# The layer norm of a gated recurrence, moved from rows to columns with a centring product and a spread root, in one fused kernel on one core

## Chip, cores and metric

One core of one Trainium2 chip. The metric is the time of one execution in device microseconds, from one launch of the whole program; lower is better.

## What is computed

The input x is 16 sequences of 128 tokens with 128 features, in fp32. Two blocks follow each other, each with a residual connection. The first is a bidirectional gated recurrence of four layers whose weights are the same in both directions; the second is an attention with 16 heads followed by a mixture of four experts.

```python
def _mingru(x, Wz, bz, Wh, bh):                 # Wz = Wh = ctx[l], bz = bh = cond[l]
    z = sigmoid(x @ Wz.T + bz)
    h_tilde = tanh(x @ Wh.T + bh)
    a = clip(1.0 - z, 1e-8, 1.0 - 1e-8)
    return _linear_scan(a, z * h_tilde)         # along the 128 tokens
def _stack(x, Wz, bz, Wh, bh, gamma, beta):
    h = x
    for i in range(4):
        h_new = _mingru(h, Wz[i], bz[i], Wh[i], bh[i])
        if i > 0:
            h_new = h_new + h
        h = _layernorm(h_new, gamma, beta)      # over the 128 features
    return h
x = x + concat(stack(ln(x)), flip(stack(flip(ln(x))))) @ fusion_W.T + fusion_b
x = x + attention_and_experts(ln(x))
```

## The kernel before

The 2048 tokens are four chunks (groups) of 512. In the recurrence the features lie on the partitions and the 512 tokens of a chunk along the free axis. A *step* is one chunk in one direction: eight steps to a layer, even ones forward and odd ones backward, 32 in all, numbered n = 8l + k. The code of every engine is written out in an order made by hand; semaphores with counts join the engines. There is one instruction stream for each engine, so an instruction that waits holds what stands behind it on its engine.

A step goes round the engines so. `gate_in` (TensorE, L701; L696 in layer 0) multiplies the layer's weights with the 512 columns in fp32. `gates` (ScalarE) takes a sigmoid into `keep_buf` (L1046) and a tanh (L1048). `decay` (GpSimd, L463) clips the sigmoid. `inflow` (VectorE, L1278) makes the scan's input, and `scan` (VectorE, L1290) runs the recurrence over the 512 columns. In layer 0 both directions share the gates, so `gate_in`, `gates` and `inflow` run for even steps only.

Then comes the layer norm, which needs the tokens on the partitions. `to_rows` (TensorE, L714 and L718) turns four 128x128 tiles of the scan's output and, from layer 1 on, adds the turned residual in PSUM. `stats` (VectorE, L1296) runs four bn_stats. `layer_norm` (GpSimd, L478 to L496) makes the coefficients of a pair of steps in a chain of eight small operations, with a power of -1/2 (L488) in it. `norm` applies them, four instructions a step, on ScalarE (L1056) in three steps of four and on VectorE (L1308) in one. `to_cols` (TensorE, through the helper `turn`, L675) turns the tiles back, and `affine` (ScalarE, L1063) writes `h` with gamma and beta. `window` in each engine's program lays the order of a pair of steps down.

Ahead of the recurrence VectorE normalises all four chunks of x (L292, L330 to L355, L360), TensorE turns them and ScalarE copies them to `xT` (L1036). Behind it stands the front of the first group: `fusion` (TensorE, L771), `front_rows` (VectorE, L1394), a layer norm of its own on VectorE (class `Norm`, L330 to L360), `turn_xn`, `xn_cols` (L1108), `keys` (L783), `queries` (L787), and the key matrix with one head in four kept, four times over (`k_even`, L1514), after which the first scores (`maxima_of`, L818) can run. In the attention loop two half tiles of scores follow each other per tile: maxima on VectorE (L1414), a second product and an exponential. `coefficients` (GpSimd, L553 to L567) serves the layer norms of the later groups, and `ranks` (TensorE, L886 to L889) counts tokens for the experts. GpSimd's constants (L522 to L542), `add_bias` of x (L502) and the zeroing of `v_z` stand between the recurrence and the attention or in the attention loop. SP issues all the loads.

Of the kernel before, what the change touches and what calls it, by code (L numbers as in the profile page):

```python
# [46 lines left out]
P = 128  # L47
# [5 lines left out]
NE = 4  # L53
# [17 lines left out]
FRONT_NORM, FIRST_NORM = (None, 0, 1, 3), (2, 4, 5, 6)  # L71
# [6 lines left out]
def build(nc, x, ctx_w, cond, fusion_w, fusion_b, ln_gamma, ln_beta, wq, bq, wk, bk, wv, bv, wo, bo,  # L78
# [7 lines left out]
    with ExitStack() as stack:  # L86
# [21 lines left out]
        gate_wT = sb("gate_wT", [P, LAYERS, P + 2])  # L108
        fw_rows = sb("fw_rows", [P, 2, P])
# [17 lines left out]
        n_buf = early[:, 1, :].rearrange("p (i t c) -> p i t c", i=4, c=P)  # L127
# [6 lines left out]
        pair_st = sb("pair_st", [P, PAIRS, 8, 6])  # L134
        pair_co = sb("pair_co", [P, PAIRS, 2, 8])
        ln_sum = sb("ln_sum", [P, 8, 2])
        ln_tmp = sb("ln_tmp", [P, 4, 8])
        minus_half = sb("minus_half", [P, 8])
        neg_gamma, neg_beta = sb("neg_gamma", [P, 1]), sb("neg_beta", [P, 1])
# [108 lines left out]
        u_ready keep_r gated b_r decay s_ready rows_ready st_r ln_p coef n_dve n_act cols_ready h_ready dve1  # L248
# [121 lines left out]
        def rows_bank(k):  # L370
            return bank[2 + k % 4]

        cols_bank, b_bank = bank[6], bank[7]

        def norm_done(l, k):

            m = l * PAIRS + k // 2
            if k % 2 == 0 and m % 2 == 0:
                return "n_dve", m // 2 + 1
            return "n_act", m + 1 + (m + k % 2) // 2  # L380
# [5 lines left out]
        def _(sp):  # L386
            xr = x.rearrange("b s d -> s b d")
            r = 0
            for v in (cond[0:LAYERS, :], ln_gamma, ln_beta, bq, bk, ln1_g, ln1_b, bv,
                      b1.rearrange("e (c d) -> (e c) d", d=P)):  # L390
                v2 = v if len(v.shape) == 2 else v.rearrange("(o d) -> o d", o=1)
                if r == 0:
                    sp.dma_start(x_rows[:, 0:TPC, :], xr[:, 0:TPC, :]).then_inc(x_in[0], 16)
                    sp.dma_start(ctx_rows[:, :, :], ctx_w[0:LAYERS].rearrange("l h i -> h l i")).then_inc(s["ctx_in"], 16)
                sp.dma_start(vec_rows[r:r + v2.shape[0], :], v2).then_inc(s["vec_in"], 16)
                r += v2.shape[0]
            for c in range(1, NG):
                sp.dma_start(x_rows[:, TPC * c:TPC * (c + 1), :], xr[:, TPC * c:TPC * (c + 1), :]).then_inc(x_in[c], 16)
# [43 lines left out]
        def _(pool):  # L442
# [3 lines left out]
            for m in (ident[:, :], ident_bf[:, :]):  # L446
                pool.affine_select(out=m, in_=m, compare_op=ALU.not_equal, fill=1.0, base=0,
                                   pattern=[[-1, P]], channel_multiplier=1).then_inc(s["ident_done"], 1)
            pool.memset(blank[:, :], 1.0).then_inc(s["blank_r"], 1)
            pool.memset(minus_half[:, :], -0.5)  # L450
# [6 lines left out]
            def decay(l, k, dirs=1):  # L457
                n, i = l * STEPS + k, k % 4
                wait(pool, "keep_r", n + dirs)
                wait(pool, "s_ready", n - 2)  # L460
                for d in ((k % 2,) if dirs == 1 else (0, 1)):
# [4 lines left out]
            LN_LINKS = 8  # L466

            def layer_norm(l, j):
                m = l * PAIRS + j

                def after(i):
                    pool.wait_ge(s["ln_p"], LN_LINKS * m + i)

                slot = j % PAIRS
                mean_e, mean_o = pair_st[:, slot, :, 1], pair_st[:, slot, :, 4]
                diff, v, var4, r = (ln_tmp[:, i, :] for i in range(4))
                wait(pool, "st_r", m + 1)
                pool.tensor_tensor(diff, mean_e, mean_o, ALU.subtract).then_inc(s["ln_p"], 1)  # L478
# [1180 lines left out]
```

## Time and profile before

| what | us |
|---|---|
| time, median of 3 runs (lowest, highest) | 330.11 (327.94, 330.77) |
| the profiled execution: first to last instruction (span) | 324.6 |
| TensorE busy | 247.6 (76%) |
| VectorE busy | 244.1 (75%) |
| ScalarE busy | 187.5 (58%) |
| GpSimd busy | 166.3 (51%) |

The page of the profile gives the span of one execution and not that execution's own device time; the median of the runs is 5.5 us above the span, which holds the launch and the end of the program. In a timeline row, the first number is the start in us from the span's start, the second the length in us of the merged instructions, then engine, line, operation, output from input, and the count. TensorE's products are pipelined: an instruction's length holds its way through the array, so the pace is read from the starts. One fp32 product is two loads of weights (PEld) and two MATMULs in the trace; a turn is one of each. PEclk is the clock that TensorE was granted, as a share of its upper level.

### The profile page before, as it was taken

To read this page: it belongs to the slowest core of one execution; us is meant where nothing else is said; L and a number is where in the kernel's file an instruction comes from. 1 tells how busy PE (TensorE), PEld (TensorE's weight loads), DVE (VectorE), ACT (ScalarE), POOL (GpSimd) and SP (SyncE) were. 2 spreads that over 40 slices of the span, in tenths; PEclk is the share of its full clock that TensorE was granted. 3 is DMA by queue.
4 is the path that set the end of the run, shared out by engine and by line. 5 is a ranking of instruction groups with operands and counts; after the bars stand their busy time and mean duration, and the time that the engine had idled before them with its cause. 6 is when DMAs were issued, how large, how long until landed. Compare 5 with 4: busy or idle time off the path is not lost.

```text
span 324.6 us, 7284 instructions
## 1 busy us (share of the span) xinstructions
PE 247.6 (76%) x2319; PEld 167.3 (52%) x2319; DVE 244.1 (75%) x670; ACT 187.5 (58%) x408; POOL 166.3 (51%) x349
## 2 busy tenths in 40 slices
PE   1567658686687866688799999799899978579960
PEld 1234425455455546354455556455555768479860
DVE  4996879989879797477457577859988778728881
ACT  3224598898977996545664765555556433325410
POOL 2315567656755566612384157566143254735674
PEclk9996699999988999559999999999999997979995
DMA  4799950000000000000000000010015254446600
GB/s 143 206 333 336 336 154 2 1 0 2 0 0 1 4 0 2 0 0 0 2 2 0 6 2 1 6 64 2 2 71 163 68 159 124 150 115 197 178 25 22
DMA packets 22011, 23.37 MB, mean 72 GB/s; under 512 B 1841, under 2 KB 18638, under 8 KB 21974
## 3 DMA queue, kind: packets, MB, share of 16 engines
q1 hardware_dynamic: 20598, 19.72, 21.3%
q0 software_dynamic: 1376, 3.18, 2.8%
q8 instruction: 19, 0.31, 0.4%
q14 instruction: 18, 0.15, 0.2%
HBM read 10.80 MB, written 12.29 MB: 71 GB/s over the span
## 4 chain that ended last, share of the span: by engine, by line
PE 32%; DVE 31%; POOL 15%; issue 11%; SPq 3%; DMA 3%; ACT 3%; DVEq 1%; POOLq 1%; ACTq 0%
PE scores L818 7%; POOL ln_tmp L488 6%; PE bank L867 6%; DVE pair_st L1296 5%; DVE early L1290 5%; DVE mneg L1414 3%; PE bank L675 2%; PE scores L966 2%; PE scores L834 2%; DVE early L360 2%; DVE sums L1422 1%; PE scores L701 1%; PE bank L981 1%; PE bank L771 1%; PE scores L838 1%
## 5 line engine op out<-in xcount | busy, mean ns | idle before, releaser
L1414 DVE TENSOR_REDUCE mneg<-scores 128x8 bf16<-128x1024 f32 x32 | 38.9, 1219 | 27.7 <-PE scores L818 27.7
L1150 ACT ACTIVATE probs<-scores 128x1024 f32<-128x1024 f32 x32 | 33.0, 1030 | 29.6 <-PE scores L838 29.5
L1290 DVE TENSOR_TENSOR_SCAN early<-a_both,bank 128x512 f32<-128x512 f32 x32 | 38.8, 1212 | 4.7 <-issue 4.4
L463 POOL TENSOR_SCALAR a_both<-early 128x508 f32<-128x508 f32 x32 | 19.7, 614 | 33.1 <-ACT early L1046 29.2
L675 PE MATMUL bank<-ident,early 128*128 128x128 f32 x136 | 24.7, 313 | 8.1 <-DVE early L360 3.5
L714 PE MATMUL scores<-ident,early 128*128 128x128 f32 x64 | 15.9, 313 | 17.5 <-DVE early L1308 16.5
L590 POOL DMA_INDIRECT sorted_rows<-pay,place x16 | 16.2, 1011 | 21.4 <-DVE place L1472 17.9
L488 POOL TENSOR_TENSOR ln_tmp<-ln_tmp,minus_half 128x8 f32<-128x8 f32 x16 | 26.4, 1649 | 1.3
L1046 ACT ACTIVATE early<-scores,gate_wT 128x512 f32<-128x512 f32 x28 | 20.0, 713 | 9.1 <-PE scores L696 3.5
L1056 ACT ACTIVATE early<-bank,pair_co 128x128 f32<-128x128 f32 x64 | 24.4, 487 | 0.7 <-POOLq L496 0.7
L1220 ACT ACTIVATE h_fwd<-scores,b_at 128x128 f32<-128x128 f32 x47 | 14.2, 364 | 18.2 <-PE scores L966 18.2
L966 PE MATMUL scores<-h_bwd,w_of 128*128 128x128 f32 x152 | 22.5, 295 | 2.7 <-issue 1.4
L675 PEld LDWEIGHTS bank<-ident,early 128*128 128x128 f32 x136 | 18.2, 160 | 11.9 <-DVE early L360 4.1
L714 PEld LDWEIGHTS scores<-ident,early 128*128 128x128 f32 x64 | 9.9, 163 | 27.4 <-issue 27.4
L1278 DVE SCALAR_TENSOR_TENSOR bank<-early,scores 128x512 f32<-128x512 f32 x28 | 19.2, 687 | 6.3 <-ACT scores L1048 5.6
L981 PE MATMUL bank<-w_s,h_fwd 128*128 x152 | 22.1, 293 | 2.3 <-DVE h_fwd L1582 2.3
L714 PE MATMUL bank<-ident,early 128*128 128x128 f32 x64 | 14.6, 297 | 11.0 <-ACT early L1056 11.0
L966 PEld LDWEIGHTS scores<-h_bwd,w_of 128*128 128x128 f32 x152 | 19.8, 204 | 5.0 <-issue 5.0
L981 PEld LDWEIGHTS bank<-w_s,h_fwd 128*128 128x128 f32 x152 | 20.1, 206 | 3.4 <-issue 3.4
L714 PEld LDWEIGHTS bank<-ident,early 128*128 128x128 f32 x64 | 9.4, 152 | 22.3 <-issue 21.5
L818 PE MATMUL scores<-k_even,q_cols 32*128 32x512 f32 x64 | 18.5, 702 | 3.1 <-DVE mneg L1414 1.6
L1144 ACT ACTIVATE mnegT<-bank,row 128x128 bf16<-128x128 f32 x64 | 18.3, 376 | 3.7 <-PE bank L853 3.6
(240 smaller groups left out, 694.3 us busy)
## 6 DMA issues: line engine op xcount, KB each, us to landing
sorted_rows<-blank SPq DMA_DIRECT2D x1, 8710.0 KB, 32.7
w_of<-in_L_ffn_W_dram SPq DMA_DIRECT2D x19, 256.0 KB, 3.0
late<-sorted_rows SPq DMA_DIRECT2D x15, 130.0 KB, 2.4
x_rows<-in_x_dram SPq DMA_DIRECT2D x4, 256.0 KB, 3.2
w_s<-in_L_ffn_W_dram SPq DMA_DIRECT2D x4, 256.0 KB, 4.1
x_rows<-sorted_rows SPq DMA_DIRECT2D x4, 130.0 KB, 2.4
ctx_rows<-in_ctx_dram SPq DMA_DIRECT2D x1, 256.0 KB, 3.4
ctx_rows<-in_L_ffn_b_dram SPq DMA_DIRECT2D x1, 256.0 KB, 32.5
```

The costliest lines, as they stand in the source:

```text
L463: pool.tensor_scalar(a_buf[d][:, (k // 2) % 2, :, keep], tiles(keep_buf[:, i, :])[:, :, keep], CLAMP_HI, CLAMP_LO, ALU.min, ALU.max).then_ ...
L488: pool.tensor_tensor(r, v, minus_half[:, :], ALU.pow).then_inc(s["ln_p"], 1)
L675: return pe.transpose(dst, src, ident[0:n, 0:n])
L714: last = pe.matmul(dst, s_buf[:, k % 4, t * P:(t + 1) * P], ident[:, :], is_transpose=True, start=True, stop=(n < STEPS))
L818: last = pe.matmul(scores[:, max_at(n, h) + i, :], q_cols[rows, g % 2, at], k_own[g % 2][rows, t, :, :].rearrange("p j c -> p (j c)"), sta ...
L966: last = pe.matmul(hidden_half(i, c), w1_of[:, i % W1_BUFS, cols], xs[:, i % 4, :], start=True, stop=True)
L981: last = pe.matmul(dst, hidT[:, i % 2, c * P:(c + 1) * P], w2_s[:, bass.ds(at + c * P, P)], start=False, stop=(c == FC - 1))
L1046: act.activation(keep_buf[:, i, :], src, ACT.Sigmoid, bias=w[:, P + 1:P + 2], scale=-sign).then_inc(s["keep_r"], dirs)
L1056: last = act.activation(n_buf[:, k % 4, i, :], rows_bank(k)[:, i * P:(i + 1) * P], ACT.Identity, scale=pair_co[:, slot, 0, at + i:at + i + 1],
L1150: act.activation(probs[:, n % 2, :, :].rearrange("p (i h j) q -> p h i j q", i=2, j=4)[:, h], exp_banks, ACT.Exp, scale=SCALE).then_inc(s[ ...
L1290: dve.tensor_tensor_scan(out_s, a, b, 0.0, ALU.mult, ALU.add).then_inc(s["s_ready"], 1)
L1414: dve.tensor_reduce(mneg[:, n % 2, h::2, 0:4], high_banks if max_at(n, h) else low_banks, AX.X, ALU.max, negate=True).then_inc(s["mx_r"], 1)
```

## The change

- The layer norm stays with features on the partitions. `center` multiplies the scan's output by 1/128 - I (`ncen`), and `residual_in` the residual by gamma times (I - 1/128) (`cen_g`) into the same PSUM bank: both are fp32 products of 512 columns. `square` (ScalarE) writes the squares and the centred values. `variance` (TensorE) multiplies each of the four 128x128 tiles of squares, as weights, with one column of 1/128. `spare` (ScalarE) copies the 128x4 result with eps, `root` (GpSimd) raises it to -1/2. `spread` (TensorE) turns four broadcast columns of it, so that each token's root stands on all partitions, and `scale` (VectorE) multiplies centred values and roots into `h`.
- Gone are `to_rows`, `stats`, `layer_norm`, `norm`, `to_cols` and `affine`. Gamma and beta are folded into the gates' weights and biases, into `cen_g` and into the fusion.
- The order is by steps, and the gates run two steps ahead. x's chunks 1 to 3 go through the same centring (as steps -3 to -1); chunk 0 keeps its norm in rows.
- The first group's fusion, rows and statistics stand between the last scans, with `coefficients` on GpSimd in place of VectorE's chain. VectorE makes one head matrix of the first tile alone, and GpSimd the other three. ScalarE's load of the exponential's table stands in step 30.
- GpSimd's constants come ahead of the recurrence; `add_bias` and the zeroing of `v_z` go between its steps.
- ScalarE issues the loads of the gates' weights and of the vectors; SP issues x first.

Names and banks:

```diff
-FRONT_NORM, FIRST_NORM = (None, 0, 1, 3), (2, 4, 5, 6)
+FRONT_NORM, FIRST_NORM = (0, 1, 2, 4), (3, 5, 6, 7)
+AHEAD = 2
+XC = 3
+BEHIND = 3
+RING = 2
...
+        def cen_bank(n):
+            return bank[2 + n % RING]
+        def root_bank(n):
+            return bank[4 if n % 2 == 0 else 6]
```

GpSimd:

```diff
+            pool.tensor_scalar(cen[:, :], ident[:, :], 1.0, -1.0 / P, ALU.mult, ALU.add).then_inc(s["cen_r"], 1)
...
+            def root(n):
+                e = n + XC
+                pool.wait_ge(s["var_r"], e + 1)
+                wait(pool, "spread_p", e - 1)
+                pool.tensor_tensor(root_rows[:, e % 2, :], var_rows[:, e % 2, :], minus_half[:, 0:TPC],
+                                   ALU.pow).then_inc(s["root_r"], 1)
...
+            for m in range(NSTEP - 1):
...
+                    decay(m + AHEAD)
+                root(m - 1)
+                if m in (8, 12, 16, 20):
+                    add_bias((m - 8) // 4)
+                if m in (10, 14, 18, 22):
+                    zero_odd((m - 10) // 4)
...
+            coefficients(0, 0)
+            root(NSTEP - 2)
+            root(NSTEP - 1)
             pool.wait_ge(s["bc_in"], 16 * 4)
             skip_rows(0)
+            own_queries(0)
+            own_keys(0)
```

TensorE:

```diff
+            def residual_in(n):
+                wait(pe, "centred_r", n + XC - 1)
+                if n >= STEPS:
+                    pe.wait_ge(s["scaled"], n - STEPS + XC + 1)
+                    pe.matmul(cen_bank(n)[:, :], cen_g[:, :], h[n % 2][:, chunk_of(n)], start=True, stop=False)
+            def center(n):
...
+                pe.wait_ge(s["s_ready"], n + 1)
+                pe.matmul(cen_bank(n)[:, :], ncen[:, :], s_buf[:, n % 4, :], start=(n < STEPS), stop=True).then_inc(s["cen_p"], 1)
+            def variance(n):
+                e = n + XC
+                pe.wait_ge(s["sq_r"], e + 1)
+                wait(pe, "var_r", e)
+                for t in range(TPC):
+                    last = pe.matmul(var_bank[:, t:t + 1], squares[:, e % 2, t * P:(t + 1) * P], mean_col[:, :],
+                                     start=True, stop=True)
+                last.then_inc(s["var_p"], 1)
+            def spread(n):
+                e = n + XC
+                pe.wait_ge(s["root_r"], e + 1)
+                wait(pe, "scaled", e - 1)
+                dst = root_bank(n)
+                for t in range(TPC):
+                    last = turn(dst[:, t * P:(t + 1) * P], root_rows[:, e % 2, t:t + 1].to_broadcast([P, P]))
+                last.then_inc(s["spread_p"], 1)
...
+            def step(m):
+                if m + AHEAD < STEPS:
+                    if m % 2 == 0:
+                        gate_in(m + AHEAD)
+                elif m + AHEAD < NSTEP:
+                    gate_in(m + AHEAD)
+                if m == NSTEP - 2:
+                    pe.wait_ge(s["b_r"], NSTEP - 1)
+                    fusion(0, bank[0])
+                residual_in(m)
+                spread(m - 2)
+                if m == 3:
+                    prepare()
+                if m == 5:
+                    fusion_bias()
+                variance(m - 1)
+                center(m)
...
+            for m in range(NSTEP):
+                step(m)
+            spread(NSTEP - 2)
             turn_xn(0, bank[0])
+            variance(NSTEP - 1)
             pe.wait_ge(s["attw_in"], 64)
+            pe.wait_ge(s["centred_r"], NSTEP + XC - 1)
             keys(0, bank[2])
-            queries(0, bank[3])
+            queries(0, bank[1])
+            spread(NSTEP - 1)
```

ScalarE:

```diff
+                    act.dma_start(ctx_rows[:, :, :], ctx_w[0:LAYERS].rearrange("l h i -> h l i")).then_inc(s["ctx_in"], 16)
+                act.dma_start(vec_rows[r:r + v2.shape[0], :], v2).then_inc(s["vec_in"], 16)
...
+            def square(n):
...
+                src, bias = cen_bank(n)[:, :], 0.0 if n < STEPS else cbeta[:, :]
+                act.activation(squares[:, e % 2, :], src, ACT.Square, bias=bias).then_inc(s["sq_r"], 1)
+                act.activation(centred[:, e % 3, :], src, ACT.Identity, bias=bias).then_inc(s["centred_r"], 1)
+            def spare(n):
...
+                act.activation(var_rows[:, e % 2, :], var_bank[:, 0:TPC], ACT.Identity, bias=eps_col[:, :]).then_inc(s["var_r"], 1)
...
+            for m in range(NSTEP + 1):
+                square(m - 1)
+                n = m + AHEAD
+                gated = n < NSTEP and (n >= STEPS or n % 2 == 0)
+                if gated:
+                    keep_of(n)
+                spare(m - 1)
+                if gated:
+                    tanh_of(n)
+                if m == NSTEP - 2:
+                    act.activation(sums[:, 0:TPC], ident[:, 0:TPC], ACT.Exp)
...
```

VectorE:

```diff
+            def scale(n):
+                e = n + XC
+                dve.wait_ge(s["centred_r"], e + 1)
+                dve.wait_ge(s["spread_p"], e + 1)
+                dst = xT[:, (e + 1) * CHUNK:(e + 2) * CHUNK] if n < 0 else h[n % 2][:, chunk_of(n)]
+                last = dve.tensor_tensor(dst, centred[:, e % 3, :], root_bank(n)[:, :], ALU.mult)
+                last.then_inc(s["scaled"], 1)
+            for m in range(NSTEP - 1):
+                if m % 2 == 0 or m >= STEPS:
+                    inflow(m)
+                scale(m - BEHIND)
+                scan(m)
...
+            inflow(NSTEP - 1)
             front_rows(0, fused=bank[0])
-            front = Norm(ch, x1_tile)
-            window(LAYERS - 1, PAIRS + 1, scans=False, before_norm=lambda: front.finish(ch, xn_tile, "xn_r"))
+            SharedNorm(FRONT_NORM[0], 0, x1_tile)
+            scale(NSTEP - 1 - BEHIND)
+            scan(NSTEP - 1)
+            scale(NSTEP - 3)
+            dve.wait_ge(s["norm_co_r"], FRONT_NORM[0] + 1)
...
+            scale(NSTEP - 2)
...
-                last = dve.tensor_scalar(k_own[0][:, :, j, :], tiles(bank[2][:, :]), col(R_BK), own[:, j:j + 1],
+                last = dve.tensor_scalar(k_own[0][:, 0, j, :], bank[2][:, 0:P], col(R_BK), own[:, j:j + 1],
                                          ALU.add, ALU.mult)
```

## Rows read from the trace of the kernel before

**Rows 1.** The windows, all engines: busy us and counts, granted clock, DMA share, GB/s.

```profile
26.00:34.00 8.00, 5.11 (x12) 2.68 (x12) 5.55 (x16) 4.58 (x11) 4.21 (x10) 0.71 1.09 337
...
46.00:69.00 23.00, 16.48 (x103) 11.44 (x101) 21.37 (x51) 20.82 (x43) 14.99 (x37) 1.00 0.01 2
...
122.60:140.00 17.40, 10.91 (x52) 6.87 (x50) 11.06 (x42) 9.90 (x22) 10.43 (x40) 0.70 0.00 1
...
160.00:200.00 40.00, 39.81 (x565) 23.36 (x561) 25.58 (x36) 24.12 (x54) 21.10 (x37) 1.00 0.01 2
```

**Rows 2.** Timeline, VectorE: the inflow of steps 0, 8 and 31.

```profile
17.28 0.67 DVE L1278 SCALAR_TENSOR_TENSOR bank<-early,scores 128x512 f32<-128x512 f32 x1
...
43.51 0.70 DVE L1278 SCALAR_TENSOR_TENSOR bank<-early,scores 128x512 f32<-128x512 f32 x1 [1.23 <-ACT scores L1048]
...
120.65 0.68 DVE L1278 SCALAR_TENSOR_TENSOR bank<-early,scores 128x512 f32<-128x512 f32 x1
```

**Rows 3.** Timeline, TensorE: four turns, one gate product, the next turn.

```profile
76.01 0.60 PE L675 MATMUL bank<-ident,early 128*128 128x128 f32 x4
...
76.44 1.02 PE L701 MATMUL scores<-h_bwd,gate_wT 128*128 128x512 f32 x2
...
77.31 0.27 PE L714 MATMUL scores<-ident,early 128*128 128x128 f32 x1
```

**Rows 4.** Timeline, TensorE's weight loads: two products of 16 columns in a row.

```profile
230.27 0.30 PEld L886 LDWEIGHTS bank<-mask,low_tri 128*128 128x128 f32 x2 [0.20 <-DVE before L1459]
...
230.49 0.30 PEld L887 LDWEIGHTS bank<-before,ones_f 128*128 128x128 f32 x2
```

**Rows 5.** Timeline, TensorE: first of eight fusion products (128 columns), and the turn behind.

```profile
122.36 0.39 PE L771 MATMUL scores<-fwT,h_fwd 128*128 128x128 f32 x2
...
124.14 0.60 PE L675 MATMUL bank<-ident,early 128*128 128x128 f32 x4
```

**Rows 6.** Groups by line and form, 46 to 98 us: scan, sigmoid, clip.

```profile
L1290 DVE TENSOR_TENSOR_SCAN early<-a_both,bank 128x512 f32<-128x512 f32 x16 | 19.4, 1212 | 1.9 <-issue 1.7
...
L1046 ACT ACTIVATE early<-scores,gate_wT 128x512 f32<-128x512 f32 x16 | 11.5, 719 | 1.3 <-PE scores L701 0.9
...
L463 POOL TENSOR_SCALAR a_both<-early 128x508 f32<-128x508 f32 x16 | 9.8, 610 | 10.8 <-ACT early L1046 8.7 <-POOL pair_co L494 2.0
```

**Rows 7.** One line, GpSimd's power of 128x4: duration ns min/median/max.

```profile
L563 POOL TENSOR_TENSOR norm_tmp<-norm_tmp,minus_half x7: 1017/1039/1389, 154.9 to 265.0; 128x4 f32<-128x4 f32 x7
```

**Rows 8.** Timeline: group 1's rows, then first and last of eight coefficient operations.

```profile
152.04 0.68 DVE L1394 TENSOR_TENSOR x<-x_rows,bank 128x512 f32<-128x512 f32 x1
...
153.70 0.20 POOL L553 TENSOR_TENSOR norm_tmp<-norm_st 128x4 f32<-128x4 f32 x1 [5.81 <-DVE norm_st L1377]
...
156.14 0.20 POOL L567 TENSOR_TENSOR norm_co<-norm_sum,norm_tmp 128x4 f32<-128x4 f32 x1
```

**Rows 9.** Timeline, start: the first gate product, the norm of chunks 1 and 2.

```profile
10.46 2.04 PE L696 MATMUL scores<-early,gate_wT 128*128 128x512 f32 x2 [0.84 <-ACT early L1036]
...
12.62 3.95 DVE L360 TENSOR_SCALAR early<-x_rows,co 128x128 f32<-128x128 f32 x8
```

**Rows 10.** Timeline, ScalarE: zeroing of v_z in layer 0.

```profile
40.24 1.92 ACT L1096 ACTIVATE v_z<-ident 128x2048 f32<-128x2048 f32 x1
```

**Rows 11.** Timeline, tail: norm, head matrix, scores of half tiles 0-1 and 2.

```profile
131.88 1.11 DVE L360 TENSOR_SCALAR xn<-x,co 128x128 f32<-128x128 f32 x4
...
137.20 2.97 DVE L1514 TENSOR_SCALAR k_even<-scores,vec,own 128x512 f32<-128x512 f32 x4 [4.21 <-PE scores L783]
...
140.31 2.71 PE L818 MATMUL scores<-k_even,q_cols 32*128 32x512 f32 x8 [1.51 <-DVE k_even L1514]
...
146.67 1.15 PE L818 MATMUL scores<-k_even,q_cols 32*128 32x512 f32 x4
```

**Rows 12.** Timeline, ScalarE: the load of the exponential's table.

```profile
141.19 1.28 ACT L1168 ACT_TABLE_LOAD   x1
```

**Rows 13.** Timeline, GpSimd: the fusion's bias, added in the attention loop.

```profile
198.31 1.27 POOL L502 TENSOR_TENSOR x_rows<-x_rows,fb_bc 128x512 f32<-128x512 f32 x1
```

More of the change, by code:

```diff
@@ new lines, in prepare @@
+            def prepare():
+                pe.wait_ge(s["b_r"], 4)
+                pe.wait_ge(s["fw_in"], 16)
+                pe.matmul(bank[1][:, 4:5], cen[:, :], col(R_BETA), start=True, stop=True)
+                pe.matmul(bank[1][:, 0:LAYERS], vec_rows[0:LAYERS, :], ident[0:LAYERS, 0:LAYERS], start=True, stop=False)
+                for l in range(1, LAYERS):
+                    pe.matmul(bank[1][:, l:l + 1], gate_wT[:, l, 0:P], col(R_BETA), start=False, stop=(l == LAYERS - 1))
+                for a in range(2):
+                    last = turn(bank[1][:, (a + 1) * P:(a + 2) * P], fw_rows[:, a, :])
+                last.then_inc(s["prep_T"], 1)
@@ L677, in _, with fusion_bias @@
+            def fusion_bias():
+                pe.wait_ge(s["b_r"], 6)
+                pe.wait_ge(s["prep_cols"], 5)
+                pe.wait_ge(s["consts"], 1)
+                for a in range(2):
+                    last = pe.matmul(bank[0][:, 0:P], ones_f[:, :], fw_beta[:, a, :], start=(a == 0), stop=(a == 1))
+                last.then_inc(s["fb_p"], 1)
             pe.wait_ge(s["ident_done"], 4)
@@ new lines, in _ @@
+            pe.wait_ge(s["prep_cols"], 1)
+            raw_turn(3, bank[0])
+            pe.wait_ge(s["cen_r"], 5)
+            center(-3)
+            center(-2)
+            variance(-3)
+            pe.wait_ge(s["x_norm"], 1)
+            for t in range(TPC):
+                last = turn(bank[7][:, t * P:(t + 1) * P], x0_rows[:, t, :])
+            last.then_inc(s["x_rowsT"], 1)
+            pe.wait_ge(s["prep_cols"], 2)
+            gate_in(0)
+            spread(-3)
+            residual_in(-1)
@@ L1061, in affine @@
-            def affine(l, k):
-                wait(act, "cols_ready", l * STEPS + k + 1)
-                act.activation(h[k % 2][:, chunk_of(k)], cols_bank[:, :], ACT.Identity,
-                               scale=neg_gamma[:, :], bias=neg_beta[:, :]).then_inc(s["h_ready"], 1)
-            def window(l, j, first=0, last=PAIRS, layer0=False):
-                gates(l, 2 * j, layer0)
-                if first <= j - 3 < last:
-                    norm(l, 2 * j - 5)
-                    affine(l, 2 * j - 6)
-                if not layer0:
-                    gates(l, 2 * j + 1)
-                if first <= j - 2 < last and j % 2:
-                    norm(l, 2 * j - 4)
-                if first <= j - 3 < last:
-                    affine(l, 2 * j - 5)
@@ new lines, in _ @@
+            act.activation(gate_b[:, 0, 1:2], bank[6][:, R_COND:R_COND + 1], ACT.Identity, scale=-1.0).then_inc(s["prep_cols"], 1)
+            square(-3)
+            raw(3, bank[0])
+            square(-2)
+            act.wait_ge(s["cen_r"], 5)
+            spare(-3)
+            act.wait_ge(s["x_rowsT"], 1)
+            act.activation(xT[:, 0:CHUNK], bank[7][:, :], ACT.Identity).then_inc(s["x_cols"], 1)
+            act.wait_ge(s["prep_cols"], 2)
+            act.wait_ge(s["b1_r"], 3)
+            keep_of(0)
```

509 lines of the change are left out of this document (184 added, 325 removed).

## Prediction

> **What bounds the kernel now.** I read the busy time by stages first. In the recurrence, between 46 and 69 us, VectorE works 21.4 of 23 us and ScalarE 20.8, while TensorE has 16.5 and waits [rows 1]: the first two set the pace, and TensorE's wait costs nothing. Then I took the beat from one instruction that each step has once, the inflow on VectorE: step 8 at 43.51, step 31 at 120.65, so 77.1 us for 23 steps, 3.35 a step [rows 2]. Behind step 31 stands a tail until the attention runs: its third half tile of scores starts at 146.67 [rows 11], 26.0 us after that inflow, with the clock at 0.70 of its upper level in the middle of it [rows 1]. From 160 on TensorE is busy 39.8 of 40 us [rows 1], in work that the change leaves alone. So three lengths matter: start to step 8, steps 8 to 31, and the tail.
>
> **Steps 8 to 31.** The change takes statistics, norm and affine from VectorE and ScalarE and gives TensorE products in their place. Per step of layers 1 to 3 TensorE gets:
> - three fp32 products of 512 columns (gate, residual, centring). One holds TensorE from 76.44 to 77.31, 0.87 us at the upper level, loads hidden [rows 3]: 2.61.
> - four turns for the spread, 76.01 to 76.44: 0.43 [rows 3].
> - four variance products with 128x128 weights and one moving column. The trace has none with one column. The nearest are the rank products with 16 columns: each is two loads, and the next begins 0.22 us later [rows 4], no sooner than fusion's products of 128 columns (eight in 1.78 us, 0.22 each [rows 5]). Few columns save nothing, as the loads set the pace: 4 x 0.22 = 0.88. Bounds: 0.43, if they run at a turn's pace (one load's worth each), and 0.89 by fusion's pace.
>
> That is 3.92. I take 3.95, since the load of the product behind a variance has little to hide beneath. The spread's source is a broadcast column, which the trace doesn't show as weights; between a turn's pace and a full product's (0.89) I take the turn's. So a step lies between 3.5 and 4.4.
>
> The others need less: VectorE inflow 0.70 [rows 2], scan 1.21 [rows 6] and scale, which is new and taken as the group's row addition of the same shape, 0.68 [rows 8], 2.6 together; ScalarE four passes of 512 columns at 0.72 [rows 6] (square and copy are new there; less is possible, more isn't likely, as the tile is the same) and a small copy, 3.1; GpSimd clip 0.61 [rows 6] and power 1.04 [rows 7], 1.65. The new chain centre, square, variance, copy, power, spread crosses three engines but spans two steps: the spread of step m-2 follows its variance by three products, 2.6 us, and needs a small copy (as GpSimd's small ones, 0.20 [rows 8]), the power and three hand-overs that I estimate at 0.15 to 0.25 each: 1.8. It waits for nothing, nor does the scan, which is done some 2.7 us ahead of its centring. `add_bias` (1.27 [rows 13]) every fourth step fits into GpSimd's idle time. So TensorE, which waited, becomes the bound: 23 x 3.95 = 90.9 against 77.1, **+13.7** (bounds +3.4 and +24).
>
> The Trainium skill (TensorE: Matmul & The Clock Gate, Packing small matmuls — row/col tiling) says that weights load beside a running product only where the two use different row groups. By that every product here would pay its two loads of 0.11 as well, a step would be 5.0 us and the kernel near 370. The trace disagrees: fusion's products use all rows, have two loads and two streams each, and still pass in 0.22 [rows 5].
>
> **Start to step 8.** Before, the first inflow is at 17.28 [rows 2], held by VectorE's norm of chunks 1 and 2 (3.95 us from 12.62 [rows 9]), which goes. But TensorE now has, ahead of the first gate, twelve more turns of raw x, two centrings and a variance, at the lower level at first, where a product took 2.04 [rows 9]. I get the first inflow at 17 again (16.5 to 19). In layer 0 the eight steps hold centring, spread and variance (2.18 each, 17.4), three gates of this layer and two of the next (4.4) and the weights' preparation (nine small products and two turns, 1.8): 23.6 us. Two waits come on top. An odd step has neither gate nor residual, so only a centring (0.87) covers the 1.8 us chain of the root: 1 us in each of four. And ScalarE's own jobs (zeroing v_z, 1.92 [rows 10]; scaled weights) hold three squares by about 1. From step 0's gate at some 18.1 that is 30.7 us to step 8 at 48.8. Its own inflow comes about 2.8 ahead, since gates run two steps ahead: 46.0, before 43.5: **+2.5** (-1 to +8).
>
> **Tail.** Let T be the start of fusion in step 30. The inflow of step 31 runs at T+0.5. Fusion's eight products end at T+1.8 [rows 5], rows and statistics take 1.66 [rows 8]: T+3.7. The coefficients stand on GpSimd behind the root of step 29, which is done at T+5.65 (variance at T+4.0, copy, power); their eight operations last 2.64 [rows 8]: T+8.3. Norm 1.11 [rows 11], T+9.6; turn 0.43, T+10.5. ScalarE's copy of it stands behind step 31's variance copy (T+11.8): T+12.4. Keys and queries 0.87 each: T+14.3. The head matrix of one tile, a quarter of 2.97 [rows 11] and at most half of it, I take at 1.4; query copy 0.7; first scores at T+15.4. Two half tiles (2.71 before at the lower level [rows 11], half that at the upper), 0.4 of small products, 0.87 of values, and VectorE's two maxima with the queries' heads between them: third half tile at T+19.7, when GpSimd's heads of the other tiles are ready too. ScalarE's table load (1.28 [rows 12]) falls into step 30, where it delays one square by 0.9; that is in the sum. From inflow 31 it is 19.2 against 26.0: **-6.8** (-10 to -3). Part of it is time saved (head matrix, no half-clock keys), part is work moved under the last scans.
>
> GpSimd's `add_bias` leaves the attention loop (1.27 [rows 13]), but VectorE was in a maximum when it ended: nothing, at most -1.2. The loads moved to ScalarE's queue stand ahead of its first work, where it waits for them anyway; they are in the start's bounds.
>
> **Sum.** 2.5 + 13.7 - 6.8 = +9.4 on a span of 324.6, so 334. The median of the runs lies 5.5 above the span: 330.1 + 9.4 = 339.5.
>
> **Rivals.**
> 1. *The variance is cheap* (faster). If TensorE passes a one-column product at a turn's pace, a step is 3.5: 80.5 for the 23 (+3.4), the start about +0.4, the tail -7: 327. It decides from a step under 3.54 (2.5 + 23 x (step - 3.35) = 6.8). For it: so few columns to stream. Against: 16 columns cost what 128 do [rows 4, 5]. 10%. The Trainium skill (the same page, Back-to-back issue gap) gives products of up to 64 columns about 60 cycles, 25 ns: the variance would be 0.2, a step 3.27 and the kernel near 322; 0.22 for a pair of loads and streams [rows 4] is against it.
> 2. *TensorE stays at the lower level in layer 0.* Its 23.6 us of work would double, the waits (7) would vanish under it: +13 net of some, about 352. For it: 0.71 at 26 to 34 us before [rows 1]. Against: the layers behind ran at 1.00 with 16.5 of 23 busy [rows 1], and layer 0 gets that share now. 8%.
> 3. *The tail hides more.* If step 31's copy and root don't hold the front and the step is 3.75: 23 x 3.75 = 86.3 (+9.1), tail -10, start +1: 330, no change. 10%.
> 4. *The change doesn't do what it says*: if Square isn't in the table of sigmoid and tanh, each step pays two loads of 1.28 [rows 12], ScalarE 5.6 a step, near 380. 2%.
>
> **How the numbers follow.** The forecast, TensorE-bound at 3.8 to 4.1 a step, has 70% and spans 333 to 346 by itself. With rivals 2 and 3 in and 1 and 4 mostly out, 329 to 350. Slower or faster by over 1% is what a measurement of this kernel can tell: under 326.8 is part of rival 1 and unknown gains, 0.10; within, the rest of rivals 1 and 3 and the forecast's edge, 0.14; slower 0.76.
>
> **What would show it.** Right: inflow rows of layers 1 to 3 about 3.95 apart; TensorE nearly without a gap there at the upper level; VectorE and ScalarE waiting in each step; variance's eight loads 0.11 apart; inflow 31 near 137; third half tile 19 us behind it. Wrong: TensorE idle between steps while the spread waits for the power (then a chain binds); a beat near 3.3 (rival 1); turns at half pace after 20 us (rival 2); a table load in every step (rival 4).

## The result and the profile after

The changed kernel takes 343.3 us (median of 4 runs, 342.4 to 344.4) against 329.4 for the kernel before beside it: 1.044 times as long, interval 1.038 to 1.049. The profiled execution has a span of 340.6 us, 16.0 more than before. That run took 342.37, so launch and end are 1.8 us, and not the whole 5.5 by which the median of before lay above its span. So the profiled execution of before, 324.6, was some 3 us shorter than the median of its runs, and of the 16.0 us between the two profiles the medians show 13.9.

Windows of the changed kernel, all engines (columns as in [rows 1]):

```profile
26.00:34.00 8.00, 6.77 (x42) 5.15 (x41) 4.52 (x6) 4.17 (x13) 2.89 (x5) 0.93 1.09 335
50.00:73.00 23.00, 23.00 (x109) 14.31 (x108) 14.63 (x19) 15.41 (x30) 12.32 (x16) 1.00 0.00 1
140.00:145.00 5.00, 4.13 (x18) 2.06 (x16) 2.90 (x6) 3.70 (x8) 4.20 (x10) 1.00 0.00 0
145.00:150.00 5.00, 3.90 (x17) 3.66 (x18) 0.70 (x2) 1.37 (x4) 1.33 (x3) 0.54 0.01 2
160.00:170.00 10.00, 8.48 (x41) 4.76 (x39) 5.25 (x9) 3.42 (x10) 1.25 (x4) 0.70 0.00 0
```

In layers 1 to 3 TensorE is busy 23.00 of 23 us, VectorE 14.6 and ScalarE 15.4, where before it was TensorE that waited [rows 1]: the bound has changed engines. The granted clock is at the upper level there. In the tail, from 145 on, it falls, to 0.54 at first, so for most of that stretch to the lower of the two levels (1.2 and 2.4 GHz); in the 5 us ahead TensorE had been busy 4.13 at the upper one.

Timeline of VectorE, the inflow of steps 0, 8 and 31, to be held against [rows 2]:

```profile
17.75 0.70 DVE L1312 SCALAR_TENSOR_TENSOR bank<-early,scores 128x512 f32<-128x512 f32 x1 [7.92 <-ACT scores L1075]
...
46.67 0.70 DVE L1312 SCALAR_TENSOR_TENSOR bank<-early,scores 128x512 f32<-128x512 f32 x1 [0.58 <-ACT scores L1075]
...
136.25 0.70 DVE L1312 SCALAR_TENSOR_TENSOR bank<-early,scores 128x512 f32<-128x512 f32 x1
```

Start to step 8 is 3.2 us longer (46.67 against 43.51). Steps 8 to 31 take 89.58 us against 77.14: 12.4 more, 3.89 a step.

One step on TensorE (starts, not lengths, give the pace):

```profile
85.02 1.02 PE L690 MATMUL scores<-h_bwd,gate_wg 128*128 128x512 f32 x2
85.88 1.02 PE L698 MATMUL scores<-h_bwd,cen_g 128*128 128x512 f32 x2
86.73 0.60 PE L664 MATMUL bank<-ident,root_rows 128*128 128x128 f32 x4
87.17 0.95 PE L715 MATMUL bank<-mean_col,squares 128*128 128x1 f32 x8
87.98 1.11 PE L707 MATMUL scores<-early,ncen 128*128 128x512 f32 x2
88.92 1.02 PE L690 MATMUL scores<-h_fwd,gate_wg 128*128 128x512 f32 x2
```

Gate 0.86, residual 0.85, spread 0.44, variance 0.81, centre 0.94: 3.90, without a gap. The centre is 0.08 above the gate: behind the variance its load is not hidden.

The tail on TensorE: keys, queries, first scores, third half tile, first of group 1's eight fusion products, the next scores:

```profile
149.34 2.04 PE L813 MATMUL scores<-xnT,wk_s 128*128 128x512 f32 x2 [0.93 <-ACT xnT L1156]
151.18 1.56 PE L817 MATMUL scores<-xnT,wq_s 128*128 128x512 f32 x2
153.52 1.70 PE L850 MATMUL scores<-k_even,q_cols 32*128 32x512 f32 x8 [0.34 <-ACT q_cols L1166]
...
159.64 2.08 PE L850 MATMUL scores<-k_even,q_cols 32*128 32x512 f32 x4
161.65 0.80 PE L801 MATMUL bank<-fwT,h_fwd 128*128 128x128 f32 x2
...
165.36 0.95 PE L850 MATMUL scores<-k_even,q_cols 32*128 32x512 f32 x2
```

The third half tile comes 23.4 us behind the inflow of step 31, against 26.0 before [rows 2, 11]: 2.6 us gained. But the next scores follow 5.7 us behind it, where before they followed 3.05 us behind (two rows of the kernel before):

```profile
146.67 1.15 PE L818 MATMUL scores<-k_even,q_cols 32*128 32x512 f32 x4
...
149.72 0.70 PE L818 MATMUL scores<-k_even,q_cols 32*128 32x512 f32 x2
```

That gives 2.7 us back. The account of the two profiles: 3.2 + 12.4 - 2.6 + 2.7 = 15.7 of the 16.0.

### The profile page after: what moved, and what is told of

Its sections match the earlier page's. It is cut to its first block, busy times and chain, and to the rows that moved or that the text cites. A ratio compares the mean times of both kernels' runs of the same rounds, so it can differ in the third digit from the quotient of the medians.

```text
span 340.6 us, 7525 instructions
## 1 busy us (share of the span) xinstructions
PE 295.4 (87%) x2519; PEld 196.2 (58%) x2519; DVE 218.3 (64%) x480; ACT 181.4 (53%) x389; POOL 162.0 (48%) x279
## 3 DMA queue, kind: packets, MB, share of 16 engines
q1 hardware_dynamic: 20016, 19.45, 20.1%
## 4 chain that ended last, share of the span: by engine, by line
PE 63%; DVE 16%; issue 6%; POOL 3%; DMA 3%; ACT 3%; DVEq 1%; ACTq 1%; POOLq 0%; SPq 0%
PE scores L707 9%; PE bank L715 8%; PE scores L850 8%; PE bank L899 6%; PE scores L698 6%; PE scores L690 6%; PE bank L664 5%; DVE mneg L1397 3%; PE bank L801 2%; DVE h_fwd L1566 2%; PE scores L866 2%; DMA vec_rows<-in_L_ffn_b_dram 1%; PE scores L682 1%; PE scores L870 1%; DVE h_bwd L1575 1%
## 5 line engine op out<-in xcount | busy, mean ns | idle before, releaser
L475 POOL TENSOR_TENSOR root_rows<-var_rows,minus_half 128x4 f32<-128x4 f32 x35 | 35.6, 1018 | 42.4 <-ACT var_rows L1092 41.8
L715 PEld LDWEIGHTS bank<-mean_col,squares 128*128 128x128 f32 x280 | 35.3, 197 | 2.4 <-ACT squares L1084 1.8
L707 PE MATMUL scores<-early,ncen 128*128 128x512 f32 x64 | 36.3, 650 | 0.0
L715 PE MATMUL bank<-mean_col,squares 128*128 128x1 f32 x280 | 34.5, 244 | 0.8 <-ACT squares L1084 0.8
L664 PEld LDWEIGHTS bank<-ident,root_rows 128*128 128x128 f32 x140 | 17.1, 139 | 25.1 <-issue 17.8
L1092 ACT ACTIVATE var_rows<-bank,eps_col 128x4 f32<-128x4 f32 x35 | 9.2, 264 | 39.5 <-PE bank L715 39.4
L664 PE MATMUL bank<-ident,root_rows 128*128 128x128 f32 x140 | 21.4, 276 | 4.5 <-ACT centred L1085 2.4
L1333 DVE TENSOR_TENSOR h_fwd<-centred,bank 128x512 f32<-128x512 f32 x16 | 11.0, 686 | 21.4 <-PE bank L664 21.4
L1333 DVE TENSOR_TENSOR h_bwd<-centred,bank 128x512 f32<-128x512 f32 x16 | 11.0, 687 | 17.7 <-PE bank L664 17.7
L1069 ACT ACTIVATE early<-scores,gate_b 128x512 f32<-128x512 f32 x28 | 19.3, 688 | 2.4 <-PE scores L682 2.1
```

Of the source, the lines that this page charges most:

```text
L475: pool.tensor_tensor(root_rows[:, e % 2, :], var_rows[:, e % 2, :], minus_half[:, 0:TPC], ALU.pow).then_inc(s["root_r"], 1)
L664: return pe.transpose(dst, src, ident[0:n, 0:n])
L707: pe.matmul(cen_bank(n)[:, :], ncen[:, :], s_buf[:, n % 4, :], start=(n < STEPS), stop=True).then_inc(s["cen_p"], 1)
L715: last = pe.matmul(var_bank[:, t:t + 1], squares[:, e % 2, t * P:(t + 1) * P], mean_col[:, :], start=True, stop=True)
L1333: last = dve.tensor_tensor(dst, centred[:, e % 3, :], root_bank(n)[:, :], ALU.mult)
```

## The experiments

**Is TensorE's sum of products the step?** The residual product of layers 1 to 3 was left out (the layer's input is then not added), and in a second kernel issued twice.

```diff
-                    pe.matmul(cen_bank(n)[:, :], cen_g[:, :], h[n % 2][:, chunk_of(n)], start=True, stop=False)
...
-                pe.matmul(cen_bank(n)[:, :], ncen[:, :], s_buf[:, n % 4, :], start=(n < STEPS), stop=True).then_inc(s["cen_p"], 1)
+                pe.matmul(cen_bank(n)[:, :], ncen[:, :], s_buf[:, n % 4, :], start=True, stop=True).then_inc(s["cen_p"], 1)
```

```diff
-                    pe.matmul(cen_bank(n)[:, :], cen_g[:, :], h[n % 2][:, chunk_of(n)], start=True, stop=False)
+                    pe.matmul(cen_bank(n)[:, :], cen_g[:, :], h[n % 2][:, chunk_of(n)], start=True, stop=True)
+                    pe.matmul(cen_bank(n)[:, :], cen_g[:, :], h[n % 2][:, chunk_of(n)], start=True, stop=False)
```

> The residual's centring product is left out in layers 1 to 3, so the residual connection is missing from what is computed; nothing else changes. Theory (TensorE's products set the step): a step falls by one product of 0.86 us, from 3.91 to 3.05, 23 steps by 20 us, and the run to about 323. Rival (the chain centre, square, variance, power, spread or the exchange between engines sets the step and TensorE only looks full): the step stays at 3.8 to 3.9 and the run near 342.

> The residual's centring product is made twice in layers 1 to 3, the second over the first, so the result is that of the changed kernel. Theory (TensorE's products set the step): 3.91 + 0.86 = 4.77 a step, 23 steps by 20 us more, the run near 363. Rival (a chain with slack on TensorE): less than half of that.

Without it: 324.7 us (0.991 of before, 0.983 to 0.999). Twice: 364.8 (one run). The inflow of steps 8 and 31 on VectorE, first without, then twice:

```profile
47.73 0.70 DVE L1311 SCALAR_TENSOR_TENSOR bank<-early,scores 128x512 f32<-128x512 f32 x1 [0.58 <-ACT scores L1074]
...
120.64 0.70 DVE L1311 SCALAR_TENSOR_TENSOR bank<-early,scores 128x512 f32<-128x512 f32 x1
```
```profile
50.78 0.69 DVE L1313 SCALAR_TENSOR_TENSOR bank<-early,scores 128x512 f32<-128x512 f32 x1 [0.58 <-ACT scores L1076]
...
159.25 0.70 DVE L1313 SCALAR_TENSOR_TENSOR bank<-early,scores 128x512 f32<-128x512 f32 x1
```

From the inflow of step 9 on (51.35 and 54.40; 50.29 in the changed kernel) that is 3.15 a step without and 4.77 twice, against 3.91. A product of 0.86 us put in moves each step by 0.86: in the changed kernel the sum is the step. Taken out, it moves the step by 0.76 only. The steps then alternate between 3.07, about TensorE's sum of 3.05, and 3.25: in every other one the spread starts 1.04 us behind the gate in place of 0.85. In both it starts 0.25 behind the end of its root (76.78 and 77.03 in one of the longer), where in the changed kernel the root ends 1.1 ahead of the spread (85.62 and 86.73). So without the product the chain through the root seems to begin to bind; that is read from the rows and was not tested. TensorE's busy time, 22.93 of 23 us without the product, does not show these waits.

**The clock in the tail.** Five products of 384 columns that nothing reads were put into TensorE's waits:

```diff
+            def filler(times=1):
+                for _ in range(times):
+                    pe.matmul(bank[7][:, P:4 * P], ident[:, :], gate_wg[:, :, :].rearrange("p l c -> p (l c)"),
+                              start=True, stop=True)
...
+            filler()
             spread(NSTEP - 2)
             turn_xn(0, bank[0])
             variance(NSTEP - 1)
+            filler()
...
                     values(0, bank[5])
+                    filler(3)
```

> Five products of 384 columns that nobody reads (0.64 us each at the upper level) are put where TensorE waits in the tail: one behind the last centring, one behind step 31's variance, three behind the first values. Theory (the tail's saving went to the clock, which falls to the lower level in these waits): the granted clock stays at 1.00 from 140 to 170, keys take 1.0 instead of 2.0, fusion of group 1 1.8 instead of 3.7, and the run is 4 to 6 us shorter than the changed kernel, near 338. Rival (the tail is a chain of hand-overs, and the clock is only a companion): the run is within 1 us of the changed kernel or longer.

In the profiled run the clock is 1.00 from 140 to 170, the span 334.6. Timeline of TensorE in this kernel, the same rows of the tail:

```profile
148.41 1.10 PE L813 MATMUL scores<-xnT,wk_s 128*128 128x512 f32 x2 [0.18 <-ACT xnT L1164]
...
157.21 1.13 PE L850 MATMUL scores<-k_even,q_cols 32*128 32x512 f32 x4
158.27 0.49 PE L801 MATMUL bank<-fwT,h_fwd 128*128 128x128 f32 x2
...
160.25 0.70 PE L850 MATMUL scores<-k_even,q_cols 32*128 32x512 f32 x2
```

Keys 1.10 for 2.04, the third half tile 20.5 us behind inflow 31 (136.69), and the next scores 3.04 behind that, as before the change. But the four runs spread: 336.3 and 338.1 at a mean clock of 0.974 and 0.965, 343.0 and 343.4 at 0.946 and 0.945 (median 340.6, ratio 1.042, 1.033 to 1.052). The median gained little, and only one of the runs has a profile to say where the clock stood.

So the changed kernel was timed once more as it was, beside other runs:

> The changed kernel as it is, once more, on the chip of the other runs of this call. If the granted clock in the stretch after the last inflow is what spreads the times, the runs lie between 336 (upper level through the tail) and 344 us, and the time goes with the mean clock of the run; if the tail's clock always falls at the same place, all lie at 342 to 344.

340.7 (338.5 to 342.6, ratio 1.039, 1.034 to 1.045), and here the profiled run, span 336.8, has its keys at the upper level with the same wait of 0.93 us ahead:

```profile
148.27 1.10 PE L813 MATMUL scores<-xnT,wk_s 128*128 128x512 f32 x2 [0.93 <-ACT xnT L1156]
...
157.13 2.07 PE L850 MATMUL scores<-k_even,q_cols 32*128 32x512 f32 x4
```

The third half tile is 20.6 behind inflow 31 (136.55). Group 1's fusion ran at half pace again (159.13 to 162.84). The four times go with the mean clock: 338.5 and 339.0 at 0.961 and 0.964, 342.4 and 342.6 at 0.938. So the fall ahead of the keys comes in one of the two profiles of this kernel and not in the other (2.8 us); where the clock fell in the runs without a profile is not shown.

The tail is not the only place where it falls: the first eight steps are the same in nine profiles of this study (the changed kernel's and those of its variants with fp32 squares). From inflow 0 to inflow 8 they take 28.8 to 28.9 us in four, with a granted clock of 0.79 to 0.86 from 34 to 42 us, and 30.5 to 31.8 in five, with 0.50 to 0.71.

Group 1's fusion ran at half pace in all nine profiles of the changed kernel and its variants without the unread products (six of its eight products in the one with the delayed heads below), and at full pace in the three with them. As a median, filling the tail is not told from not filling it on this kernel.

**Is the last variance, ahead of the keys, what costs?** Step 31's variance was moved behind keys and queries, its copy, spread and scale accordingly.

```diff
-            variance(NSTEP - 1)
             pe.wait_ge(s["attw_in"], 64)
             pe.wait_ge(s["centred_r"], NSTEP + XC - 1)
             keys(0, bank[2])
             queries(0, bank[1])
-            spread(NSTEP - 1)
+            variance(NSTEP - 1)
```

> Step 31's variance, its copy and spread are moved behind the keys and queries of the first group, on TensorE, ScalarE and VectorE; the work is the same. Theory (the front's column copy stood behind the variance copy on ScalarE, and the keys behind the variance on TensorE): keys start about 1.6 us sooner after the turn, scores about 2, the run is near 341. Rival (the front is held by the norm's coefficients and the clock alone): no change, 343.

344.2 (339.3 to 345.0, ratio 1.046): nothing gained. The keys took 1.10 at 148.01, 10.8 us behind inflow 31 (137.22), where the profile above with the same clock has 11.7: 0.9 us sooner of the 1.6 expected. But the third half tile then waited for GpSimd's heads of the keys and came 20.7 behind the inflow, as there (20.6):

```profile
157.95 1.77 PE L850 MATMUL scores<-k_even,q_cols 32*128 32x512 f32 x4 [1.29 <-POOL k_even L587]
```

And the clock fell behind the keys. Windows of this kernel:

```profile
155.00:160.00 5.00, 2.26 (x6) 0.74 (x7) 3.01 (x7) 1.75 (x8) 4.13 (x7) 0.83 0.00 0
160.00:170.00 10.00, 7.79 (x41) 4.93 (x44) 4.89 (x8) 3.19 (x6) 1.54 (x6) 0.67 0.00 0
170.00:200.00 30.00, 29.03 (x378) 16.11 (x372) 15.57 (x20) 17.76 (x39) 12.20 (x22) 0.85 0.01 2
```

**What is the front's place between the last scans worth?** It was put back behind step 31's scan; the last two scales and step 31's variance and spread then stand ahead of its norm and turns.

```diff
-                if m == NSTEP - 2:
-                    pe.wait_ge(s["b_r"], NSTEP - 1)
-                    fusion(0, bank[0])
...
+            pe.wait_ge(s["b_r"], NSTEP)
+            fusion(0, bank[0])
             spread(NSTEP - 2)
-            turn_xn(0, bank[0])
             variance(NSTEP - 1)
+            spread(NSTEP - 1)
+            turn_xn(0, bank[0])
...
-            coefficients(0, 0)
             root(NSTEP - 2)
             root(NSTEP - 1)
+            coefficients(0, 0)
```

> The changed kernel with the first group's front (fusion, rows, statistics, coefficients, norm) moved behind step 31's scan, its coefficients behind the last two roots on GpSimd. Steps 8 to 31 as they were (3.9 us). Theory that the place of the front between the last scans is worth what it takes out of the chain: rows and statistics 1.66 and coefficients 2.6 us come after the scan, keys start 14 to 16 us behind inflow 31 in place of 11.7 to 13.1, the third half tile 23 to 25 in place of 20.6 to 23.4, and the time is 342 to 346 us. Rival, that the coefficients hold up step 30's root on GpSimd by as much as they gain: keys 12 to 13.5 us behind inflow 31, the time that of the changed kernel, 339 to 343 us.

348.8 (347.2 to 350.1, ratio 1.062, 1.055 to 1.069). Its TensorE, with inflow 31 at 137.93, then VectorE's norm and what GpSimd did beside it:

```profile
153.38 1.12 PE L664 MATMUL scores<-ident,xn 128*128 128x128 f32 x4 [4.07 <-DVE xn L1388]
155.27 2.05 PE L810 MATMUL scores<-xnT,wk_s 128*128 128x512 f32 x2 [0.78 <-ACT xnT L1155]
...
165.63 2.08 PE L847 MATMUL scores<-k_even,q_cols 32*128 32x512 f32 x4
```
```profile
151.26 2.06 DVE L1388 TENSOR_SCALAR xn<-x,norm_co 128x128 f32<-128x128 f32 x4 [1.16 <-POOLq L556]
```
```profile
151.42 1.30 POOL L568 TENSOR_TENSOR pay<-x,b2ln_bc 128x512 f32<-128x512 f32 x1 [0.24 <-POOL norm_co L554]
```

Keys 17.3 us behind the inflow, the third half tile 27.7. That is 4.3 us of the trace against the changed kernel's profile, whose keys ran at the same level; 0.95 of it is the norm, 2.06 for 1.11, which now runs beside an addition of GpSimd's. Without that the place is worth some 3.4, still more than expected. The medians lie 5.5 to 8 apart, but in this profile the start is 1.7 us longer too (inflow 8 at 48.35). TensorE's wait of 4.07 shows what is no longer covered. The rival, that the coefficients ahead of step 30's root eat the gain, falls.

**Where do 1.5 us behind the first scores go?** The forecast had 4.3 us from the first scores to the third half tile, with VectorE's two maxima and the queries' heads between them; the second maximum ended 5.8 us behind the first scores. In the changed kernel the queries' heads on VectorE run beside GpSimd's:

```profile
155.84 2.33 DVE L1504 TENSOR_SCALAR q_even<-q_cols,own 128x128 f32<-128x128 f32 x4
```
```profile
153.57 2.28 POOL L587 TENSOR_SCALAR q_even<-q_cols,own 128x384 f32<-128x384 f32 x4 [2.54 <-ACT q_cols L1166]
155.83 2.27 POOL L587 TENSOR_SCALAR k_even<-k_cols,own 128x384 f32<-128x384 f32 x4
```

GpSimd's were held back until the two maxima:

```diff
+            pool.wait_ge(s["mx_r"], 2)
             own_queries(0)
             own_keys(0)
```

> The changed kernel with GpSimd's head matrices of the first group held back until VectorE has done the first two maxima. In the changed kernel VectorE's four head operations on the queries took 2.33 us while GpSimd built its own heads, and the same four on the keys 1.36 us when GpSimd didn't work. Theory that the two engines hinder each other: VectorE's queries take 1.3 to 1.5 us now and the second maximum ends 0.9 us sooner behind the first scores. Rival, that the queries' four cost 2.33 by their source (SBUF, not PSUM): 2.33 still. The third half tile needs GpSimd's key heads, which come 4.5 us behind the second maximum, so the time is 2 to 4 us longer than the changed kernel's in both.

344.8 (one run). VectorE's row in it:

```profile
155.46 0.87 DVE L1505 TENSOR_SCALAR q_even<-q_cols,own 128x128 f32<-128x128 f32 x4
```

0.87 in place of 2.33: VectorE is held up by 1.46 us beside GpSimd. GpSimd is not: its heads take 2.28 and 2.27 here as well. The second maximum ends 4.3 us behind the first scores in place of 5.8. The rival, that the source in SBUF costs 2.33, falls. (The delayed heads cost it back: TensorE waits 4.32 us for them.)

**The price of the variance.** Squares and the column of 1/128 in bfloat16; each square is rounded, nothing else.

```diff
-        squares = sb("squares", [P, 2, CHUNK])
+        squares = sb("squares", [P, 2, CHUNK], BF16)
-        mean_col, eps_col, cbeta = (sb(n, [P, 1]) for n in ("mean_col", "eps_col", "cbeta"))
+        mean_col = sb("mean_col", [P, 1], BF16)
+        eps_col, cbeta = (sb(n, [P, 1]) for n in ("eps_col", "cbeta"))
```

> The squares and the column of 1/128 are written in bfloat16 (each square is rounded to 8 bits, 1/128 is exact), nothing else changes. Theory that the variance products cost by their two passes of load and stream (0.80 us for four): one pass is 0.40 us, the step of TensorE falls from 3.90 to 3.50 us and 23 steps save 9 us: some 334 us, inflow 31 at 127. Rival, that the four cost by a fixed time each whatever the type: 3.9 us a step still, some 343 us. Between: 0.6 us for four, some 338 us.

322.3 (321.7 to 322.8), 0.981 of before (0.977 to 0.986): twice the gain expected. Its TensorE:

```profile
87.11 0.60 PE L665 MATMUL bank<-ident,root_rows 128*128 128x128 f32 x4
87.54 0.24 PE L716 MATMUL bank<-mean_col,squares 128*128 128x1 bf16 x4
87.65 1.10 PE L708 MATMUL scores<-early,ncen 128*128 128x512 f32 x2
88.59 0.59 PE L691 MATMUL scores<-h_bwd,gate_wg 128*128 128x512 f32 x1
```

The four products take 0.11 us in place of 0.81, and the step 3.20. Half the passes explain a half, not this: a pass of load and stream takes 0.10 in fp32 (eight) and 0.03 in bfloat16 (four).

With the unread products as well:

> The bfloat16 squares together with the five unread products in TensorE's waits of the tail. If the two add up: 9 us from the steps and 3 to 6 us from the tail's clock, 328 to 331 us. If the clock falls elsewhere for it: 334 us or more, as the squares alone.

318.6 (316.9 to 321.7), 0.969 of before (0.965 to 0.973); the interval lies below that of the squares alone. The tail: inflow 31 at 119.14, third half tile at 137.54, 18.4 behind it (20.1 without the fill), the next scores 3.04 later. On this kernel the fill does pay.

**The residual on VectorE.**

```diff
+                first.then_inc(s["scan_r"], 1)
+                dve.wait_ge(s["scan_r"], n - STEPS + 1)
+                dve.wait_ge(s["scaled"], n - STEPS + XC + 1)
+                dve.scalar_tensor_tensor(out=s_buf[:, k % 4, :], in0=h[d][:, chunk_of(n)], scalar=col(R_GAMMA),
+                                         in1=s_buf[:, k % 4, :], op0=ALU.mult, op1=ALU.subtract).then_inc(s["s_ready"], 1)
```

> In layers 1 to 3 the residual product (0.86 us of TensorE in each step) is replaced by one VectorE operation on SBUF after each scan (gamma x h minus the scan, then one product with I-1/128). TensorE is left with 3.05 us a step (as in the run without the product: 3.17), VectorE has scan 1.21, inflow 0.70, scale 0.62 and the new 0.6 to 0.75 with a wait of 0.1: 3.25 to 3.4. Theory that the step is the busier engine's sum: VectorE's 3.3 us is the step, 23 steps save 0.6 us each, 14 us, some 329 us. Rival, the chain through the step (scan, residual, centre, square, variance, root, spread, scale, gate, tanh, inflow) becomes the bound because a link of 0.75 us is added to it: 3.6 us or more a step, both engines with gaps, some 336 us.

325.6 (322.9 to 329.9), 0.987 of before (0.981 to 0.993). Timeline of VectorE in it:

```profile
81.97 0.70 DVE L1312 SCALAR_TENSOR_TENSOR bank<-early,scores 128x512 f32<-128x512 f32 x1
82.57 0.68 DVE L1341 TENSOR_TENSOR h_bwd<-centred,bank 128x512 f32<-128x512 f32 x1
83.17 1.21 DVE L1325 TENSOR_TENSOR_SCAN early<-a_both,bank 128x512 f32<-128x512 f32 x1
84.42 0.75 DVE L1332 SCALAR_TENSOR_TENSOR early<-h_fwd,vec,early 128x512 f32<-128x512 f32 x1
85.27 0.70 DVE L1312 SCALAR_TENSOR_TENSOR bank<-early,scores 128x512 f32<-128x512 f32 x1
```

3.30 a step here, VectorE with waits of under 0.1 us: the bound is handed on to it, and the chain through the step does not bind yet.

**Both, shared out:** bfloat16 squares, the unread products, and VectorE's form in odd steps only.

> bfloat16 squares and the five unread products of the run before, and the residual product on TensorE in even steps only; in odd steps VectorE does it (0.75 us). Sums of a pair of steps by the rows of the two runs: TensorE 2 x 3.20 - 0.86 = 5.54, VectorE 2 x 2.55 + 0.75 + 0.1 = 5.95, ScalarE 2 x 2.97 = 5.94. Theory that the busiest engine sets the beat: 5.95 to 6.1 a pair, 3.0 a step, 23 steps 4 to 5 us shorter than with the bfloat16 squares alone: 314 us. Rival, that with three engines within 0.4 us of each other the chain from scan to scan (centre, square, variance, root, spread, scale, gate, tanh, inflow) no longer hides: 3.2 a step still or more, 318 to 320 us.

316.6 (315.2 to 318.7), 0.963 of before (0.957 to 0.968); its interval overlaps the one without the sharing, so that gain is not shown. The profile shows the steps: pairs of 6.05 as expected, but three of 6.65, and the first, which is longer still (7.07). In those four GpSimd's `add_bias` stands beside VectorE's new operation; an undisturbed one first, then one beside it, and GpSimd's:

```profile
85.86 0.75 DVE L1343 SCALAR_TENSOR_TENSOR early<-h_bwd,vec,early 128x512 f32<-128x512 f32 x1
...
91.90 1.36 DVE L1343 SCALAR_TENSOR_TENSOR early<-h_bwd,vec,early 128x512 f32<-128x512 f32 x1
```
```profile
91.44 1.28 POOL L484 TENSOR_TENSOR x_rows<-x_rows,fb_bc 128x512 f32<-128x512 f32 x1
```

## Why the prediction came out as it did

The direction, the engine that becomes the bound and, within 0.06 us, the size of the steps were right; the time was 3.8 us low, and the tail is where it failed. That it missed by no more is partly luck: between the two profiles the sum is 6.6 us short (16.0 for 9.4), and some 3 of that don't show in the medians, because the profiled execution of before was a short one.

- *Steps 8 to 31:* +12.4 for +13.7. 3.89 a step for 3.95. The gate and the spread are as taken (0.86, 0.44). The variance was sized from fusion's pace of 0.22 a product and measured 0.20; the load behind it cost 0.08 where 0.03 was left for it. No engine but TensorE bound, as said: 0.86 us put into it moved each step by 0.86.
- *Start:* +3.2 for +2.5. The first inflow at 17.75 for 17. Odd steps of layer 0 do wait, 1.18 and 1.23 us in two of them, where 1 was taken; the trace puts the wait down to ScalarE's copy of the centred values, and the root ends at the same time (copy 23.59, root 23.55; 30.20, 30.21). Five other profiles have these eight steps 1.6 to 2.9 us longer, so that the term came so close is partly the execution.
- *Tail:* -6.8 was forecast, -2.6 and then +2.7 came. This is the step that failed: "From inflow 31 it is 19.2 against 26.0" counted every product at the upper level and ended at the third half tile. Of its chain the first half held: norm done at T+9.2 for T+9.6, and with the upper level kept the keys start at T+12.2 for T+12.4 (136.26 is T in the run with unread products) and the first scores at T+14.9 for T+15.4. Three terms were missing. The turns, variance, keys and queries at the lower level: 2.8 us, in the profiled execution and not in each. VectorE's query heads beside GpSimd's: 1.5 us in both profiles. The third half tile and group 1's fusion at the lower level: 2.7 us. That the front between the scans hides work was right, and worth 3.4 to 4.3 us of the trace.
- *Rivals.* The cheap variance did not come: 0.81, not 0.43. It does with bfloat16, and the kernel then beats the one before, as that rival's threshold of 3.54 a step says (3.20). Layer 0 at the lower level did not come in the profiled execution (0.93 at 26 to 34 us, more than the 0.71 of [rows 1]); in part it came in others, down to 0.50 from 34 to 42 us, for up to 3 us. The clock also fell in the tail, which no rival asked about. Square needed no table load: ScalarE's square takes 0.69 us, with no load ahead of it in the steps.
- *The rules of the Trainium skill weighed there* (both TensorE: Matmul & The Clock Gate, the sections named there). By the row-group rule a step would be 5.0 us; at 3.90 it does not hold for these products. The 25 ns of an issue gap is far from the 0.20 us of an fp32 product, and agrees with the bfloat16 products' 0.11 for four.

What is open: why the clock falls ahead of the keys in one execution and not in the next, with the same waits ahead, and why it falls for longer in layer 0 in some. Nothing run here separates that.

## What to carry to other kernels

Before work goes to the engine that waits, add up its new step product by product from starts in the trace, and hold the sum against the old beat: here TensorE had some 0.95 us of idle in a step of 3.35 (6.5 of 23 us [rows 1]), and the new products need 1.5 us more than what they replace. A product of few columns is not cheap for that: 0.20 us here with one column in fp32, 0.22 with 128. The type decided: a column sum of squares in bfloat16 turned this change from 4% slower to 2% faster. Both operands changed their type, so which of them it hangs on is not shown. In a tail with waits on TensorE, price the products behind each wait at both levels of the clock.

## What was not expected of the hardware

- Four 128x128 by one-column products: 0.81 us in fp32, 0.11 in bfloat16, a factor of 7 where the number of passes halves. The Trainium skill (TensorE: Matmul & The Clock Gate, Weight-path perf modes — Fast Weight Load (FWL) and DoubleRow) says that weights which are not fp32 and have 128 columns are read in four chunks at once; the rows agree in kind, a pass going from 0.10 to 0.03 us.
- VectorE beside GpSimd: four head operations 0.87 us alone and 2.33 beside GpSimd's; the residual's addition 0.75 and 1.36; a norm 1.11 and 2.06. GpSimd's own operations take no more time for it (2.27 and 2.27, 1.27 and 1.28). The Trainium skill (GPSIMD Engine Reference, Specifications) says that GpSimd shares its SBUF interfaces with VectorE, and names VectorE's operations with two SBUF inputs among those that contend; the addition is one, and agrees.
